# One merged order of work over four batches in place of passes, in a three-stage audio tower

## The edit

The passes, the loop and the hand-set distances are gone. Each kind of work is a lane that runs over all four batches in a fixed order: maxima `s`, their transposes and transfers `t`, scores `e`, products and attention output `v`, mixer `m`, expert set-up `f`, expert output `o`, `b0` `b`, and the load of the third head group `l`. One list, `ORDER`, merges the nine lanes by a literal string in which "m70" means the next 70 units of lane m. The PSUM ring runs on over all units of `ORDER`, and TensorE's wait at the start of a pass is gone. Every batch number is a constant. The order of groups (A0 A1, then F0 to F2 of the batch before, then A2) and the instructions in a unit stay. Some waits that the pass boundary implied are now written out, as in `no` of stage F.

```diff
-LAG, END_LAG, TURN_LAG = 0, 1, 1
-F_LEAD = 2
-HOLD = 2
-AHEAD = 5
-M_HOLD = 4
-TURN = 3
...
-GROUPS = [("A", 0), ("A", 1), ("F", 0), ("F", 1), ("F", 2), ("A", 2)]
+GROUPS = [(0, "A", 0), (0, "A", 1), (0, "A", 2)]
+for _b in range(1, B):
+    GROUPS += [(_b, "A", 0), (_b, "A", 1)] + [(_b - 1, "F", e) for e in range(E)] + [(_b, "A", 2)]
+GROUPS += [(B - 1, "F", e) for e in range(E)]
...
+def mixer():
+    m = [("M", "x"), ("M", "xt", 0), ("M", "xt", 1), ("M", "pad")]
+    m += [("M", "xe", k) for k in range(MI)]
...
+    for n in range(2 * NK):
+        m += [("M", "qk", n)] + [("M", "sp", n, k) for k in range(4)] + [("M", "pw", n)]
+        if n == 1:
+            m.append(("M", "ld", 0))
+    return m + [("M", "ld", 1)] + [("M", "v", t) for t in range(NT // 2)]
...
+LANES = {"s": [(b, k) for b, st, g in maxima_groups() for k in steps(st, "s1", g)],
+         "t": [(b, (st, w, g)) for b, st, g in maxima_groups() for w in ("mt", "md")],
+         "e": [(b, k) for b, st, g in GROUPS for k in steps(st, "s2", g)],
+         "v": product_lane(),
+         "m": [(b, k) for b in range(B) for k in mixer()],
+         "f": [(b, k) for b in range(B) for k in experts()],
+         "o": [(b, k) for b in range(B) for k in output()],
+         "b": [(b, ("A", "b0")) for b in range(B)],
+         "l": [(b, ("A", "ld", 2)) for b in range(B)]}
+
+
+def merged(turns):
+
+    left = {c: list(ks) for c, ks in LANES.items()}
+    order = []
+    for turn in turns.split():
+        for _ in range(int(turn[1:] or 1)):
+            order.append(left[turn[0]].pop(0))
+    assert not any(left.values())
+    return order
+
+
+ORDER = merged("""
+m70 s m s8 m s5 m2 s m s5 m3 t s2 m s2 t e s2 e2 m b m8 e3 m e m s2 e2 m5 v e2 m3 v2 t2 e3 v m10 v3 e2 m3 e5 v
+e2 m2 e2 m v e3 m v2 l m v2 m3 s2 m13 v m s11 m7 s t s9 e t e3 s m e3 v e m4 e s e v s b e4 s v3 s v m v t m v2
...
+o v o2 v5 f28 s3 f s7 t s4 t2 s4 e4 t3 f3 v2 e v2 e v f2 v e4 v4 e2 v3 e3 v3 e3 v5 o7
+""")
...
+UNITS = [(b, k) for b, k in ORDER if in_ring(k)]
+RING_SLOT = {u: n % RING for n, u in enumerate(UNITS)}
+OLD = {u: UNITS[n - RING] for n, u in enumerate(UNITS) if n >= RING}
...
-        def passes(eng, run):
-
-            run(Pass(PROLOGUE, -2), None)
-            run(Pass(FIRST, -1), Pass(PROLOGUE, -2))
-            with eng.Fori(0, B - 2) as i:
-                run(Pass(MID, i), Pass(MID, i - 1))
-            run(Pass(LAST, B - 2), Pass(MID, B - 3))
-            run(Pass(EPILOGUE, B - 1), Pass(LAST, B - 2))
...
-            def run(p, before):
-                if before:
-
-                    pe.wait_ge(*emptied_at(before, M_END if "A" not in before.stages else A_END))
-                for key in p.order:
+            def run():
+                for b, key in ORDER:
                     st, what = key[:2]
-                    b = p.b[st]
                     n = key[2] if len(key) > 2 else None
-                    if in_ring(key) and key in p.old:
-                        pe.wait_ge(*free_at(p, key))
+                    if (b, key) in OLD:
+                        pe.wait_ge(*emptied_at(*OLD[b, key]))
...
                     elif what == "no":
                         nc.vector.memset(f0[:, 0:1], 0.0)
                         nc.vector.memset(f0[:, T:T + 2], 0.0).then_inc(padded_f.sem, 1)
+                        if b + 1 < B:
+
+                            dve.wait_ge(*emptied_at(b + 1, M_END))
+                            dve.wait_ge(*split.at(b + 1, split.per))
                         dve.wait_ge(*var[2].at(b, 2))
                         normalise(2, hn2, h1)
```

More of the change, by code:

```diff
@@ L119, in heads_in_tiles @@
     return out
[L122 to L160, removed]
@@ L209 @@
[L209 to L242, removed]
@@ L245, in checked @@
[L245 to L255, removed]
@@ L258 @@
[L258 to L264, removed]
+GROUPS = [(0, "A", 0), (0, "A", 1), (0, "A", 2)]
+for _b in range(1, B):
+    GROUPS += [(_b, "A", 0), (_b, "A", 1)] + [(_b - 1, "F", e) for e in range(E)] + [(_b, "A", 2)]
+GROUPS += [(B - 1, "F", e) for e in range(E)]
+GROUP_NO = {g: n for n, g in enumerate(GROUPS)}
+SLOT = (0, 1, 1)
@@ new lines, in maxima_groups, with products, product_lane @@
+def maxima_groups():
+    out = [(0, "M", 0), (0, "A", 1), (0, "A", 2)]
+    for b in range(1, B):
+        out += [(b, "M", 0), (b, "A", 1)] + [(b - 1, "F", e) for e in range(E)] + [(b, "A", 2)]
+    return out + [(B - 1, "F", e) for e in range(E)]
+def products():
+    return [(b, (st, "pv", g, i)) for b, st, g in GROUPS for i in range(NT)]
+def product_lane():
+    out = []
+    for b, st, g in GROUPS:
+        out += [(b, (st, "pv", g, i)) for i in range(NT)] + [(b, (st, "yt", g))]
+        if (st, g) == ("A", NG - 1):
+            out += [(b, ("A", "ot", k)) for k in range(NK)] + [(b, ("A", "p", t)) for t in range(NT // 2)]
+    return out
@@ new lines, in mixer @@
+def mixer():
+    m = [("M", "x"), ("M", "xt", 0), ("M", "xt", 1), ("M", "pad")]
+    m += [("M", "xe", k) for k in range(MI)]
+    for k in range(MI):
+        m += [("M", "cv", k, tap) for tap in range(TAPS)]
+        if k:
+            m += [("M", "th", k - 1), ("M", "h", k - 1)]
+    m += [("M", "th", MI - 1), ("M", "h", MI - 1)]
+    for k in range(MI):
+        m += [("M", "xg", k), ("M", "zg", k), ("M", "g", k)]
+    m += [("M", "y", t) for t in range(NT // 2)]
+    m += [("M", w) for w in ("m0", "r0", "n0", "m1", "r1", "n1")] + [("M", "nt", k) for k in range(NK)]
+    for n in range(2 * NK):
[3 more added lines that the diff above has]
+    return m + [("M", "ld", 1)] + [("M", "v", t) for t in range(NT // 2)]
@@ new lines, in experts, with output @@
+def experts():
+    f = [("F", w) for w in ("mo", "rs", "no", "bo")] + [("F", "n2", k) for k in range(NK)]
+    for n in range(E):
+        f.append(("F", "fq", n))
+        f += [("F", "cv", k) for k in range(3)] if n == 0 else [("F", "hi", n)] + [("F", "lo", n, k) for k in range(3)]
+    f += [("F", "hi", 0)] + [("F", "lo", 0, k) for k in range(3)]
+    f += [("F", "vg", t) for t in range(NT // 2)]
+    return f + [("F", w) for w in ("ga", "gp", "g1", "e1", "g2", "e2", "g3")]
+def output():
+    return [("F", "o2", k) for k in range(NK)] + [("F", "p2", t) for t in range(NT // 2)] + [("F", "st")]
@@ L278, in in_ring, with checked, follows @@
     return k[:2] in EMPTIER
-UNITS = {st: [k for k in MID if k[0] == st and in_ring(k)] for st in "MAF"}
-FILL_AT = {k: n + 1 for ks in UNITS.values() for n, k in enumerate(ks)}
-EMPTY_AT, EMPTY_PER = {}, {}
+UNITS = [(b, k) for b, k in ORDER if in_ring(k)]
+RING_SLOT = {u: n % RING for n, u in enumerate(UNITS)}
+OLD = {u: UNITS[n - RING] for n, u in enumerate(UNITS) if n >= RING}
+FILL_AT, EMPTY_AT = {}, {}
 for _st in "MAF":
+    FILL_AT |= {u: n + 1 for n, u in enumerate(u for u in UNITS if u[1][0] == _st)}
     for _e in ("act", "dve"):
[L286 to L292, removed]
+        EMPTY_AT |= {u: n + 1 for n, u in enumerate(u for u in UNITS if u[1][0] == _st and EMPTIER[u[1][:2]] == _e)}
+PRODUCTS = products()
+SPLIT_AT = {n: c + 1 for c, n in enumerate(k[2] for k in experts() if k[1] == "hi")}
+def checked():
+    at = {u: n for n, u in enumerate(ORDER)}
+    def follows(b, key, b2, key2):
+        assert not (0 <= b < B and 0 <= b2 < B) or at[b, key] < at[b2, key2], (b, key, b2, key2)
+    for b in range(B):
+        follows(b, ("A", "mt", 2), b + 1, ("M", "s1", 0, 0, 0))
+        follows(b, ("F", "mt", 0), b, ("F", "s1", 2, 0, 0))
+        follows(b, ("F", "mt", 2), b + 1, ("F", "s1", 0, 0, 0))
+        follows(b, ("F", "g3"), b, ("F", "yt", 0))
+        follows(b, ("F", "yt", 2), b + 1, ("F", "g1"))
+        follows(b, ("F", "pv", 2, NT - 1), b + 1, ("F", "vg", 0))
+        follows(b, ("F", "s2", 2, NT - 1, 0), b + 1, ("F", "fq", 0))
+        follows(b, ("F", "o2", 1), b + 1, ("F", "yt", 0))
+checked()
 class Tally:
@@ L301, in at @@
     def at(self, b, k):
[L303 to L320, removed]
+        return self.sem, b * self.per + self.start + k
 O_IN = 0
@@ L449, in audio_tower @@
         zeroed = sem("zeroed")
-        filled = {st: tally(f"filled_{st}", len(UNITS[st])) for st in "MAF"}
-        emptied = {se: tally("emptied_%s_%s" % se, n) for se, n in EMPTY_PER.items()}
+        filled = {st: sem(f"filled_{st}") for st in "MAF"}
+        emptied = {(st, e): sem(f"emptied_{st}_{e}") for st in "MAF" for e in ("act", "dve")}
         x_in = tally("x_in", 16)
@@ L492, in audio_tower, with ring, filled_at, emptied_at @@
         block = ctx.enter_context(nc.Block())
[L494 to L499, removed]
-        def emptied_at(p, key):
-            return emptied[key[0], EMPTIER[key[:2]]].at(p.b[key[0]], EMPTY_AT[key])
-        def free_at(p, key):
-            return emptied_at(p, p.old[key])
-        def one(ap, b):
-            i, off = b
-            return ap[i + off:i + off + 1] if isinstance(i, int) else ap[off:][bass.ds(i, 1)]
-        def passes(eng, run):
-            run(Pass(PROLOGUE, -2), None)
-            run(Pass(FIRST, -1), Pass(PROLOGUE, -2))
```

(156 more changed lines are left out.)

196 lines of the change are left out of this document (85 added, 111 removed).

## The program it belongs to

```python
def _L0_tok_ref(x, ...):                       # stage M, the mixer
    xe = einsum('bld,ed->ble', x, W_in)
    h = silu(conv4(xe) + conv_b)               # depthwise, 4 taps
    y = einsum('blf,df->bld', silu(h @ W_x.T) * silu(h @ W_z.T), W_out)
    return gamma * (y - mean) / (std + EPS) + beta
def _L0_attn_ref(x, ...):                      # stage A: 12 heads of 16, causal
    q, k, v = split(x @ w_attn.T + b_attn)
    return softmax(causal(q k^T / sqrt(D))) v @ w_proj.T + b_proj
def _L0_ffn_ref(x, ...):                       # stage F: 3 gated causal attention experts of 64
    ys = [softmax(causal(q_e k_e^T * scale)) v_e for e in range(3)]   # e=0: conv3 on q
    return (ys * w_e) @ Wp + bp                # w_e: softmax gate, top 2
h = _L0_tok_ref(x)
h = h + _L0_attn_ref(_layernorm(h))
h = h + _L0_ffn_ref(_layernorm(h))
```

## Baseline

| | before |
|---|---|
| median of three runs | 961.65 us (960.92 to 966.73) |
| the profiled execution, its own time / span | 963.99 us / 962.2 us |
| PE busy | 764.4 us, 79% |
| DVE busy | 498.4 us, 52% |
| ACT busy | 321.2 us, 33% |
| mean granted TensorE clock | 0.887 |

### One profiled run, no edit

One profiled execution on the slowest core, in us unless ns is written; L12 is line 12 of the kernel. 1 busy time (PEld: TensorE's weight loads), 2 busy tenths in 40 slices (PEclk: granted clock), 3 DMA queues, 4 the chain that ended last, 5 costly groups with the idle time before them and its releaser, 6 DMA issues.

```text
span 962.2 us, 12559 instructions
## 1 busy us (share of the span) xinstructions
PE 764.4 (79%) x4568; PEld 487.4 (51%) x4568; DVE 498.4 (52%) x1068; ACT 321.2 (33%) x445; POOL 79.2 (8%) x85
## 2 busy tenths in 40 slices
PE   4582567897768888998897897989888799986595
PEld 3361344464336454565566464566556455664364
DVE  1645555515654686338554667337556755213821
ACT  1110103233133463323332564213342653432231
POOL 3013000011000200011001100101002000001000
PEclk9795778798779998999998898998899999986698
DMA  6000630002242000200522000200511002000000
GB/s 172 2 1 0 176 84 6 2 1 49 72 121 71 4 2 1 50 2 1 145 74 75 1 2 1 50 1 1 162 57 49 2 3 49 2 25 1 1 2 25
DMA packets 27881, 37.12 MB, mean 39 GB/s; under 512 B 2637, under 2 KB 27353, under 8 KB 27694
## 3 DMA queue, kind: packets, MB, share of 16 engines
q1 hardware_dynamic: 27822, 36.32, 14.1%
HBM read 19.97 MB, written 16.34 MB: 38 GB/s over the span
## 4 chain that ended last, share of the span: by engine, by line
PE 55%; DVE 19%; issue 8%; ACT 7%; DMA 7%; POOL 1%; SPq 1%; DVEq 0%; ACTq 0%; POOLq 0%
PE ps L613 19%; PE acc L679 10%; PE ps L624 9%; PE ps L664 4%; DVE m L1120 3%; PE ps L642 3%; DVE m L1116 3%; DMA ks<-stackd 3%; PE ps L604 3%; DMA xin<-x_dram 2%; DVE cv L1040 2%; PE ps L660 2%; PE ps L634 1%; PE ps L667 1%; DVE stats L938 1%
## 5 line engine op out<-in xcount | busy, mean ns | idle before, releaser
L867 ACT ACTIVATE pt<-ps 125x750 f32<-125x750 f32 (+4 forms) x168 | 108.3, 654 | 217.9 <-PE ps L664 123.5
L642 PE MATMUL ps<-ks,qs 96*128 96x500 bf16 (+3 forms) x384 | 95.4, 334 | 49.4 <-DMA ks<-stackd 21.4
L664 PE MATMUL ps<-qs,ks 98*128 98x250 bf16 (+3 forms) x384 | 99.7, 326 | 24.3 <-DVE mf L1112 9.1
L613 PE MATMUL ps<-cv,W 128*128 128x500 f32 (+1 forms) x288 | 96.8, 490 | 10.5 <-DVE cv L1045 10.2
L613 PE MATMUL ps<-nT,W 96*96 96x500 f32 (+3 forms) x224 | 91.5, 564 | 8.1 <-ACT ff L901 4.2
L1120 DVE TENSOR_REDUCE m<-ps 125x4 f32<-125x500 f32 (+2 forms) x72 | 71.0, 1020 | 51.9 <-PE ps L644 51.8
L1116 DVE TENSOR_REDUCE m<-ps 125x1 f32<-125x625 f32 (+1 forms) x96 | 80.0, 866 | 27.8 <-PE ps L644 27.6
L613 PEld LDWEIGHTS ps<-cv,W 128*128 128x128 f32 x288 | 54.4, 193 | 49.2 <-issue 46.1
L871 ACT ACTIVATE pt<-ps 125x1000 f32<-125x1000 f32 (+1 forms) x72 | 61.4, 865 | 47.5 <-PE ps L667 46.7
L642 PEld LDWEIGHTS ps<-ks,qs 96*128 96x128 bf16 x384 | 35.6, 105 | 82.0 <-issue 23.4
L667 PE MATMUL ps<-mask_k,idb 125*128 125x125 bf16 x360 | 76.7, 229 | 0.0
(11 more groups left out here) (150 smaller groups left out, 1123.7 us busy)
## 6 DMA issues: line engine op xcount, KB each, us to landing
stackd<-parts SPq DMA_DIRECT2D x16, 421.9 KB, 3.5
stackd<-parts SPq DMA_DIRECT2D x16, 281.2 KB, 3.9
qs<-stackd SPq DMA_DIRECT2D x8, 562.5 KB, 4.8
ks<-stackd SPq DMA_DIRECT2D x8, 562.5 KB, 6.5
xin<-x_dram SPq DMA_DIRECT2D x4, 562.5 KB
stackd<-parts SPq DMA_DIRECT2D x16, 140.6 KB, 4.0
qs<-stackd SPq DMA_DIRECT2D x8, 281.2 KB, 3.9
ks<-stackd SPq DMA_DIRECT2D x8, 281.2 KB, 5.1
```

The lines of the kernel that those rows point to most:

```text
L613: mm = nc.tensor.matmul(d[0:m, C0 + s:C0 + e], w[k], src[k][:, s:e], start=(k == 0), stop=(k == n - 1))
L642: nc.tensor.matmul(d[0:WL, c + s:c + e], qs[0:STACK, SLOT[g], h + k, P * i:P * i + WL], ks[0:STACK, SLOT[g], h + k, s:e], start=True, stop ...
L664: mm = nc.tensor.matmul(d[0:WL, c + s:c + e], ks[:, SLOT[g], h + k, P * i:P * i + WL], qs[:, SLOT[g], h + k, s:e], start=True, stop=not diag)
L867: ins = nc.scalar.activation(pt[:, i % 2, h, a0:T], ring(p, key)[0:P, C0 + a0:C0 + T], ACT.Exp, scale=HD ** -0.5 if st == "F" else DH ** -0.5)
```

## Timing with the edit

The kernel after takes 866.74 us (median of four runs, 865.69 to 868.18); the kernel before, beside it, 961.28 us. In this document a median of times takes all runs of a kernel, and a ratio only its runs in the faster of the two states that executions show, each beside runs of the kernel before.

A forecast was written before the change was run, and what follows sets the result against it. The prediction took the in-order TensorE queue as the bound, with only its gaps to win: 12 + 12 + 20 + 4 + 4 = 52 us, less about 10 for collisions, leaving 42: 920 us, range 890 to 950.

The forecast's parts named there:

- only gaps can be won: Whole kernel: TensorE is busy 764 of 962 us, matmuls stay the same, so only about 198 us of gaps can shrink.
- deduction for new collisions: Among three PSUM ring slots: new collisions should give back about 10 us of the 52 us won.
- the seam after the prologue: Second batch's x load, issued late behind the prologue's row maxima transfers, moves ahead of them: 12 us won.
- the first mixed pass: The pass following the prologue: 12 of its 32 us of TensorE gaps filled by the free merge.
- The middle passes: Two middle passes: 20 of their 54 us of gaps won, mainly at their ends, loop issue time included.
- The next to last pass and the tail: Last two passes, with gaps of 17 and 31 us: 4 us won in each.
- The way to the slower side: Maxima, taps and splits closer together; middle gaps doubled, nothing else won: about 1010 us; slower by over 1%, chance 0.10.

## Looking back

### Why the prediction had the sign right and the size wrong

**Main cause.** The order of the units inside each pass made the gain. With the old order in the new, loop-free program the kernel took 960.58 us; with the new order and no unit crossing a pass 882.95 us; with crossing 866.74 us. As ratios to the kernel before, each measured beside it, these are 0.9942, 0.9146 and 0.9019: of the 94.5 us, some 77 belong to the order inside the passes, 12 to the crossing, and 6 to the loop written out and the ring run on together.

**The step that failed: "only gaps can be won".** The prediction took PE's busy time as fixed, since the matmuls stay the same, and so put the clock at nothing without a reason. PE's busy time fell by 33 us (764.4 to 731.3). PE's gaps fell by 64 us (197.8 to 134.0) where 52 less 10 were forecast. So of the 55 us by which the gain between the two profiled executions (96.9 us) exceeds the forecast of 42, 33 are matmul time, 12 are gaps sized too low, and 10 are a deduction for new collisions of which little came.

**What the order removes.** Not one kind of wait but three, by the waits of PE before and after: on VectorE's maxima 54.4 to 19.2 us, on transfers 42.9 to 22.6, on the copy of the products 11.9 to 2.9. The old order set splits (VectorE's work that parts a float32 tensor into bf16 pieces) one or two at a time between two maxima. VectorE in the kernel before (start us, us, what):

```profile
254.90 0.80 DVE L1116 TENSOR_REDUCE m<-ps 125x1 f32<-125x625 f32 x1
255.62 0.93 DVE L1093 TENSOR_TENSOR fr<-f,parts 96x750 f32<-96x750 f32 x1
256.58 0.55 DVE L1095 CAST parts<-fr 96x750 bf16<-96x750 f32 x1
257.05 0.80 DVE L1116 TENSOR_REDUCE m<-ps 125x1 f32<-125x625 f32 x1
```

PE at the same place, with its waits in brackets:

```profile
255.75 0.49 PE L642 MATMUL ps<-ks,qs 96*128 96x500 bf16 x2 [0.74 <-DVE m L1116]
...
257.90 0.50 PE L642 MATMUL ps<-ks,qs 96*128 96x500 bf16 x2 [1.60 <-DVE m L1116]
```

The new order puts seven maxima in a row and the four splits behind them. VectorE and then PE in the kernel after:

```profile
231.72 5.48 DVE L1046 TENSOR_REDUCE m<-ps 125x1 f32<-125x625 f32 x7
237.12 0.54 DVE L1019 CAST parts<-f 96x750 bf16<-96x750 f32 x1
```

```profile
232.58 0.44 PE L576 MATMUL ps<-ks,qs 96*128 96x500 bf16 x2 [0.22 <-DVE m L1046]
...
233.29 0.49 PE L576 MATMUL ps<-ks,qs 96*128 96x500 bf16 x2 [0.22 <-DVE m L1046]
```

There PE waits 0.22 us for each, not 0.74 to 1.60. The Trainium skill states in "PSUM — Partial Sum Buffer", section "Engine vs sequencer instructions", that VectorE's queue is strictly first in, first out and that matmuls run in program order; the rows above agree, since a maximum that PE needs stands 1.5 us behind two split instructions that PE does not need. But maxima alone do not carry it: with every maximum cut to 32 keys the two orders took 919.75 and 839.87 us, still 80 us apart.

**The first stretch of the sum: the seam after the prologue and the first mixed pass, 12 + 12 us forecast, 33.6 us measured.** Of these, 24.6 us are gaps and 9.0 PE's busy time, so the two terms together fit the gaps, but by luck: the seam was sized too high and the inside of the pass too low. The seam's 12 us stood for a load of x that came late. It left the path as forecast: its wait is gone. But of the 15.0 us that PE waited for x in all, 10.5 were at the start of the kernel and only 4.5 here; all of PE's gaps from 117.3 to 160 us fell from 10.0 to 3.7 us, and with crossing undone the stage lost only 7.9 of its 33.6 us. The other 26 lie inside. The foreground of this pass (maxima, scores, products) had been that of the middle pass with the units of stage F left out, so that steps which F had kept apart stood side by side. In the kernel before, SyncE sends the row maxima at the end of a line of larger transfers:

```profile
263.51 0.33 SPq L561 DMA_DIRECT2D qs<-stackd  x1
263.88 0.48 SPq L561 DMA_DIRECT2D ks<-stackd  x1
266.31 0.32 SPq L570 DMA_DIRECT2D rowsd<-mrow  x1
270.10 0.59 SPq L572 DMA_DIRECT2D qs<-rowsd  x1
```

and PE, with nothing else in its sequence, waits for them:

```profile
272.50 0.58 PE L664 MATMUL ps<-qs,ks 98*128 98x500 bf16 x1 [6.53 <-DMA qs<-rowsd]
```

The read `qs<-rowsd` goes out when the write `rowsd<-mrow` has landed: 3.8 us after the write's issue here, but 1.4 us where the write is issued at 300.06 us and no stacked keys go out just ahead of it. In all, PE's waits for these rows fall from 6.5 to 1.0 us. The prediction read this pass as a share of idle time to be won (12 of 32 us), not wait by wait, and so missed this wait, among the longest.

**The middle passes: 20 us forecast, 48.8 measured.** The gaps fell by 28.6 us (52.7 to 24.1), so that estimate was 9 us short. The other 20 us are PE's busy time, the part that the prediction held fixed (an estimated 3 of them are 19 matmuls that now stand in other stages).

**The clock, left out of the sum.** The matmuls are the same 4568, but over the whole span their busy time fell by 33 us. Busy time times mean granted clock hardly moves: 764.4 x 0.887 = 678 us before, 731.3 x 0.925 = 676 us after, 739.6 x 0.916 = 678 us without crossing. So the fall is the clock's, of its two levels (1.2 and 2.4 GHz) more time at the higher. What the lower level costs is seen in the kernel before, where one and the same matmul took 1068 ns while 0.50 was granted (260 to 270 us) and 582 ns while 1.00 was granted (455 to 470 us):

```profile
L613 PE MATMUL ps<-nT,W 96*96 96x500 f32 x4 | 3.6, 1068 | 0.0
L613 PE MATMUL ps<-nT,W 96*96 96x500 f32 x12 | 5.5, 582 | 0.0
```

The kernel before around the first of these (length, then PE, PEld, DVE, ACT, POOL; PEclk, DMA share, GB/s):

```profile
254.00:260.00 6.00, 2.19 (x14) 0.79 (x12) 5.53 (x8) 0.40 (x1) 0.00 (x0) 0.96 0.38 118
260.00:266.00 6.00, 5.96 (x12) 2.44 (x10) 2.44 (x5) 0.21 (x1) 0.00 (x0) 0.50 0.65 178
266.00:276.00 10.00, 3.50 (x9) 1.70 (x10) 3.25 (x5) 2.20 (x3) 0.00 (x0) 0.50 0.65 173
```

The clock fell after the waits on maxima of 254 to 260 us, shown above, in which PE was busy 2.19 of 6 us; it was low before the wait of 6.53 us began, and stayed low through it. The new order is not free of this: in its row of maxima PE was busy 4.37 of the 8 us from 226 us on, and 0.57 was granted in the next 8.

That closed gaps raise the clock is read from such rows, not isolated by a run. The clock also moves between executions of one order: it was 0.878 to 0.900 in 26 runs of the kernel before, and 0.925 to 0.929 in the four of the kernel after. The profile with the loop alone written out had 0.906 and PE busy 749.9 us; against that profile the clock's part of the gain is about 19 us, not 33.

**The deduction of 10 us for new collisions.** Little of it is to be seen: the waits on the normalised rows (`hn`) grew from 23.3 to 27.5 us, and no other long wait grew by more than 1.2 us.

**The next to last pass and the tail, 4 us each: 11.1 and 3.2 measured.** In the next to last pass 5.5 us are gaps and 5.6 PE's busy time, so the term was near for gaps and lacked the clock again. In the tail 5.4 us fewer gaps stand against 2.2 us more busy time, so that 3.2 comes near 4 partly by luck. The head (up to the first maxima), left out of the sum, gave 0.2 us.

**The way to the slower side.** The prediction named a time of about 1010 us if maxima, convolution taps and splits came closer together and the middle passes' gaps doubled (its own numbers, 961.65 + 54, give 1016). An order can indeed cost time: with the old sequence of maxima and scores and only the set-up work placed as in the new order, the kernel took 988.21 us, 1.0246 of the time before (1.0197 to 1.0296). There PE's waits on maxima grew by 8 us (54.4 to 62.3), but those for the row maxima's transfers by 12 (6.5 to 18.3), so the way named is at most a part of it.

**The loop.** The Trainium skill states in "Runtime: NRT & Kernel Launch", section "Instruction fetch mechanics", that a taken branch to a target outside the instructions held costs a fetch before execution goes on, one reason why kernels prefer full unrolling where possible. The run with the loop alone written out agrees in sign: 0.9929 of the time before (0.9892 to 0.9967). It removes the register instructions too, so it does not tell the two apart.

**What stays open** is which single placements carry how much. Two readings were tried, length of the maxima and place of the set-up work, and neither alone holds the gain.

### What to carry to other kernels

With in-order engines and a short PSUM ring, the sequence of an unchanged set of instructions can be worth 8% of the time: list the waits of the bounding engine by kind, and between a result that makes a round trip and the unit that needs it put work that waits for neither. Give each pass its own sequence; a pass made by leaving stages out of another can inherit distances that no longer hold. When sizing closed gaps, ask what the clock may give back besides (here 19 to 33 us of PE's busy time, by the profile compared with), and don't expect half of a new order to give half of its gain.

### What was not expected of the hardware

Two profiles of the same order of matmuls, the loop written out or not, had mean granted clocks of 0.906 and 0.887, with PE busy 749.9 and 764.4 us; yet their spans differ by 6 us only (955.8 and 962.2), since PE's gaps were 205.9 us at the higher clock and 197.8 at the lower. One reading is that a faster matmul is partly given back as a longer wait where another engine or a transfer sets the end: PE's waits for the stacked keys were 27.3 us at the higher clock and 21.4 at the lower. No run separates this from the loop itself.
